# Copying the turned mask out of PSUM on ScalarE in a graph-attention kernel

**Profile.** One profiled execution on the slowest core, in us unless ns is written; L12 is line 12 of the kernel. 1 busy time (PEld: TensorE's weight loads), 2 busy tenths in 40 slices (PEclk: granted clock), 3 DMA queues, 4 the chain that ended last, 5 costly groups with the idle time before them and its releaser, 6 DMA issues.

```text
span 356.5 us, 9436 instructions
## 1 busy us (share of the span) xinstructions
PE 339.8 (95%) x2769; PEld 328.1 (92%) x2769; DVE 331.3 (93%) x1067; ACT 310.3 (87%) x1096; POOL 300.6 (84%) x623
## 2 busy tenths in 40 slices
PE   6999999999999999999999999999999999988982
PEld 5888999999999999999999999999999999977960
DVE  2579999999999999999999999999999999999884
ACT  2349999999999999999999999999999999999950
POOL 3858999999989999999999999999899977677761
PEclk9999999999999999999999999999999999999995
DMA  6755343444444445544355455544444333341012
GB/s 197 264 162 180 142 141 120 134 132 128 138 128 162 138 134 161 164 146 141 128 138 156 129 149 165 161 129 130 141 155 142 104 114 120 119 150 59 29 62 88
DMA packets 29753, 48.84 MB, mean 137 GB/s; under 512 B 3588, under 2 KB 8584, under 8 KB 29704
## 3 DMA queue, kind: packets, MB, share of 16 engines
q1 hardware_dynamic: 29264, 47.72, 43.0%
q10 hardware_dynamic: 440, 0.53, 0.4%
HBM read 39.72 MB, written 8.52 MB: 135 GB/s over the span
## 4 chain that ended last, share of the span: by engine, by line
PE 85%; ACT 5%; DVE 4%; DMA 2%; issue 2%; DVEq 0%; POOLq 0%; POOL 0%; ACTq 0%; SPq 0%
PE ps_xl L658 24%; PE ps_xl L683 24%; PE ps_u L708 15%; PE ps_l L679 7%; PE ps_zp L652 7%; PE ps_z L722 2%; PE ps_l L715 2%; DVE logit L522 2%; PE ps_z L735 2%; ACT prob L391 2%; DMA b_all<-in_b_dram 1%; DMA w1T<-in_W1T_dram 1%; ACT expu L420 1%; PE ps_zp L727 1%; ACT lrelu L387 1%
## 5 line engine op out<-in xcount | busy, mean ns | idle before, releaser
L315 POOL TENSOR_SCALAR attn<-prob,rden 128x128 f32<-128x128 f32 x256 | 90.4, 372 | 21.2 <-DVE rden L555 21.2
L329 POOL TENSOR_TENSOR hT_lo<-hT,hT_hi 128x256 fp32r<-128x256 f32 x128 | 91.9, 739 | 10.7 <-ACT hT_hi L396 10.7
L391 ACT ACTIVATE prob<-lrelu,negmax 128x128 f32<-128x128 f32 x256 | 98.9, 387 | 0.2 <-DVE negmax L539 0.2
L522 DVE SCALAR_TENSOR_TENSOR logit<-rows,xl,ps_zp 128x128 f32<-128x128 f32 x256 | 71.2, 338 | 0.0
L708 PE MATMUL ps_u<-attn1T,xl 128*128 128x128 f32 x512 | 67.8, 275 | 0.3 <-DVE hT L534 0.3
L708 PEld LDWEIGHTS ps_u<-attn1T,xl 128*128 128x128 f32 x512 | 62.2, 192 | 0.5 <-DVE hT L534 0.5
L420 ACT ACTIVATE expu<-ps_u,minus_one 128x512 f32<-128x512 f32 x64 | 43.9, 686 | 13.3 <-PE ps_u L708 12.4
L658 PE MATMUL ps_xl<-w_hi,xT_hi 128*128 128x260 f32 x256 | 51.9, 325 | 0.9 <-issue 0.9
L303 POOL TENSOR_TENSOR xT_lo<-xT_sb,xT_hi 128x256 fp32r<-128x256 f32 x64 | 47.9, 748 | 5.4
L496 DVE TENSOR_TENSOR xl<-ps_xl,bias 128x520 f32<-128x520 f32 x64 | 44.7, 698 | 7.7 <-PE ps_xl L658 4.7
L391 ACT ACTIVATION_READ_ACCUMULATOR prob<-lrelu,negmax 128x1 f32 x256 | 47.8, 187 | 0.0
(11 more groups left out here) (81 smaller groups left out, 787.4 us busy)
## 6 DMA issues: line engine op xcount, KB each, us to landing
rows<-score_table SPq DMA_DIRECT2D x64, 256.0 KB, 3.5
xT_sb<-in_xT_dram SPq DMA_DIRECT2D x32, 256.0 KB, 2.8
x_sb<-in_x_dram SPq DMA_DIRECT2D x32, 256.0 KB, 3.5
out_dram<-y_sb SPq DMA_DIRECT2D x32, 256.0 KB, 3.6
adj_sb<-in_adj_dram SPq DMA_DIRECT2D x32, 128.0 KB, 2.7
score_table<-row_sb SPq DMA_DIRECT2D x64, 2.0 KB
w<-in_W_dram SPq DMA_DIRECT2D x1, 512.0 KB, 5.5
w1T<-in_W1T_dram SPq DMA_DIRECT2D x1, 256.0 KB, 3.3
```

Of the source, the lines that this page charges most:

```text
L315: last = nc.gpsimd.tensor_scalar(attn1[:, g % 3, h], prob1[:, g % 2, h], rden1[:, g % 3, h:h + 1], 1.0, ALU.mult, ALU.mult)
L329: nc.gpsimd.tensor_tensor(hT_lo[:, g % 2, heads], hT[:, g % 2, heads], hT_hi[:, g % 2, heads].bitcast(F32), ALU.subtract).then_inc(h_lo_do ...
L391: return nc.scalar.activation(prob1[:, b, h], lrelu1[:, g % 3, h], ACT.Exp, bias=negmax1[:, b, h:h + 1], accum_out=den1[:, b, h:h + 1])
L522: last = nc.vector.scalar_tensor_tensor(logit1[:, g % 2, h], rows[:, g % 3, h], xl[:, g % LR, h // HH, target:target + 1], ps_mask, ALU.ad ...
```

**Old kernel.**

| | before |
|---|---|
| time, median of 3 | 357.78 us |
| the profiled execution, its own time | 358.26 us |
| its span | 356.5 us |
| TensorE busy | 339.8 us, 95% |
| VectorE busy | 331.3 us, 93% |
| ScalarE busy | 310.3 us, 87% |
| GpSimd busy | 300.6 us, 84% |
| chain that ended last | PE 85%, ACT 5%, DVE 4%, DMA 2%, issue 2% |

**Computes.**

```python
def gat_layer(x, mask, W, a_src, a_dst, bias, concat):
    xl = (x @ W).reshape(B, N, H, F)
    asrc = jnp.einsum('bnhf,hf->bnh', xl, a_src)
    adst = jnp.einsum('bnhf,hf->bnh', xl, a_dst)
    e = jax.nn.leaky_relu(asrc[:, :, None, :] + adst[:, None, :, :], 0.2)
    e = jnp.where(mask[..., None], e, -1e9)
    attn = jax.nn.softmax(e, axis=1)
    out = jnp.einsum('bsdh,bshf->bdhf', attn, xl)
    out = out.reshape(B, N, H * F) if concat else out.mean(axis=2)
    return out + bias

mask = (adj > 0) | jnp.eye(N, dtype=bool)[None]
h = jax.nn.elu(gat_layer(x, mask, W1, ..., concat=True))
h = gat_layer(h, mask, W2, ..., concat=False)
out = layernorm(x + h)
```

**Change tried.** ScalarE copies the turned mask from PSUM into a new SBUF tile with three buffers, maskT, right after its copy of the row of source scores. The four logit operations read maskT. TensorE's next mask transpose waits for that copy where it waited for the logits.

```diff
+        maskT = sb("maskT", [P, 3, P], BF16)
...
+        maskT_done = sem("maskT_done")
...
+            def maskT_out(g):
+                act.wait_ge(mask_turned, g + 1)
+                after(act, logit1_done, g - 2)
+                nc.scalar.copy(maskT[:, g % 3], ps_mask).then_inc(maskT_done, 1)
+
...
                 if live(t):
                     row_out(t)
+                if live(t - 3):
+                    maskT_out(t - 3)
                 if live(t - 10):
                     exp2(t - 10)
...
             def logits1(g):
                 dve.wait_ge(rows_in[g % 3], 16 * (g // 3 + 1))
-                dve.wait_ge(mask_turned, g + 1)
+                dve.wait_ge(maskT_done, g + 1)
                 after(dve, lrelu1_done, g - 1)
                 for h in range(H):
                     target = h % HH * HW + F + 1
-                    last = nc.vector.scalar_tensor_tensor(logit1[:, g % 2, h], rows[:, g % 3, h], xl[:, g % LR, h // HH, target:target + 1], ps_mask,
+                    last = nc.vector.scalar_tensor_tensor(logit1[:, g % 2, h], rows[:, g % 3, h], xl[:, g % LR, h // HH, target:target + 1], maskT[:, g % 3],
                                                           ALU.add, ALU.add)
...
             def mask_transpose(g):
-                after(pe, logit1_done, g)
+                after(pe, maskT_done, g)
                 pe.wait_ge(mask_done, g + 1)
```

**Predicted.** The prediction took TensorE, full at 5.04 us a step, to bound the middle of the run, leaving gains only at the draining and filling ends: 357.8 - 0.3 - 0.6 = 356.9 us, between 355.2 and 358.5.

**After the run.** Change in run time: +20.2%.

The kernel after takes 430.80 us (median of six runs, 430.41 to 431.56), the kernel before on the same chips 358.51 us (357.75 to 359.04). The ratio is 1.202, with a 95% interval from 1.2007 to 1.2033: slower by 72.3 us.

A forecast was written before the change was run, and what follows sets the result against it.

The forecast's parts named there:

- TensorE sets the pace; some 55 steps give nothing: Middle of the run: TensorE busy 50.00 of 50 us, 5.04 us a step, so shorter VectorE work saves nothing there.
- 77 ns less for each logit operation: Four logit operations a step on VectorE: 338 ns from PSUM becomes 261 from SBUF, 0.31 us a step less.
- ScalarE's idle time just takes up the copy: Steady part: the added 242 ns copy fits ScalarE's 0.25 us idle a step, filling it from 95% to nearly 100%.
- The two ends give 0.9 us: Draining from 313 us saves 0.3 us over four steps; filling, 20 to 30 us, saves 0.6 over two or three.
- The one slower outcome: Full ScalarE delays prob2T or the exponentials; TensorE waits 0.05 us in each of 55 steps: 360.5 us; slower had chance 0.08.

**Why the prediction was wrong.**

**The main cause.** The prediction was 356.9 us, between 355.2 and 358.5; the kernel took 430.80. A logit operation with both tensors in SBUF waits for the GpSimd operations that read SBUF beside it. It took 338 ns with its mask in PSUM and takes 710 ns from 100 to 300 us with the mask in SBUF. Over the whole run the 256 of them keep VectorE busy for 148.7 us where it was 71.2: 77.5 us more, against 72.3 us more in the time. With the copy kept but aimed at PSUM the operation took 338 ns and the kernel 360.22 us; with the mask in SBUF and GpSimd's three splits turned into memsets, which write and don't read (the numbers of the splits are left out), its median was 341 ns and the kernel took 361.04 us; the same memsets on the kernel before gave 358.52.

The Trainium skill, SBUF — State Buffer, section Who interferes with whom, says that a VectorE instruction with two SBUF inputs contends with a GpSimd instruction that reads SBUF and not with one that only writes. This case's runs agree on both halves: 710 ns beside readers, a median of 341 beside writers. The same section of the Trainium skill calls the shared port pair an exclusive lock. The runs agree, as far as GpSimd's operations on large tiles go: issuing its subtractions as halves, with the same elements, cut the logit operation from 710 to 542 ns and the time from 430.80 to 397.85 us, which a sharing element by element would not do. They don't show it for every GpSimd operation that reads SBUF: its rstd, 700 ns long but on 2 elements a partition, held nothing up (below), and there the measurement decides.

**"TensorE sets the pace; some 55 steps give nothing."** The reading of the kernel before was right (50.00 of 50 us busy at a granted clock of 1.00), but VectorE stood at 49.59 beside it. Four blocked operations add 1.49 us to a step, and VectorE had only 0.04 us of idle time a step to take it up. A step went from 5.04 to 6.45 us and VectorE became the limit, at 50.00 of 50. The chain of waits of the kernel after shows it: one step, from logits to logits, without any other engine's work in it.

```profile
100.81 2.29 DVE logit L531 x4
103.10 0.61 DVE xl L505
103.71 0.34 DVE stats L509
...
104.18 0.39 DVE xl L499
104.57 0.59 DVE negmax L548
105.16 0.32 DVE y_sb L554
...
105.86 0.48 DVE hT L543
106.34 0.12 issue
106.45 0.48 DVE resid L571
106.94 0.18 DVE vareps L518
107.12 2.77 DVE logit L531 x4
```

**"77 ns less for each logit operation."** This is the step that failed, twice over. I took 261 ns as the price of the instruction from SBUF, from the group of operations that make the mask out of adj_sb and mask_table. First, that price doesn't carry over: four logit operations after the change that ran while GpSimd was idle took 344 to 346 ns, no less than the 338 ns from PSUM. The two operations differ in more than the memory (types of input and output, a constant in place of a per-partition scalar); which of these makes the 80 ns was not tried. Second, the price was taken where nothing blocks: from 100 to 300 us the mask operation took 258 to 267 ns, so its mean there was sound, but GpSimd's work beside it is not what it is beside the logits, and the prediction put the neighbour's effect at nothing. The mask operation has two SBUF inputs itself, and over the whole run of the kernel before its durations were already uneven (minimum, median, maximum in ns):

```profile
L513 DVE SCALAR_TENSOR_TENSOR mask<-adj_sb,mask_table x64: 256/260/844, 9.5 to 301.3; 128x128 bf16<-128x128 int32 x64
```

The operation of 844 ns ran beside a GpSimd subtraction and ended 0.15 us after it, in the timeline of the kernel before:

```profile
20.62 0.73 POOL L303 TENSOR_TENSOR xT_lo<-xT_sb,xT_hi 128x256 fp32r<-128x256 f32 x1
20.66 0.84 DVE L513 SCALAR_TENSOR_TENSOR mask<-adj_sb,mask_table 128x128 bf16<-128x128 int32 x1
```

In the steady part it stands in front of attn, where GpSimd is idle or, in every second step, at the end of rstd:

```profile
205.00 0.70 POOL L309 TENSOR_TENSOR rstd<-vareps,minus_half 128x2 f32<-128x2 f32 x1
205.48 0.26 DVE L513 SCALAR_TENSOR_TENSOR mask<-adj_sb,mask_table 128x128 bf16<-128x128 int32 x1
```

It ends 0.04 us after rstd and takes its usual 260 ns, so rstd doesn't hold it; once, at 64.07 us, it ran from start to end inside rstd in 261 ns. Both inputs of rstd lie in SBUF, but they have 2 elements a partition. Why it doesn't block was not tried. The logits stand where GpSimd runs its splits of 128x256 almost without a pause (201.98 to 204.60). The maximum of the mask group, together with one look at what GpSimd does beside the logits at 202 us, would have given the warning before the change was made.

**"ScalarE's idle time just takes up the copy."** Right for the steady part: the copy takes 251 ns (242 expected), and with it aimed at PSUM TensorE was still busy for 50.00 of 50 us. ScalarE did not fill up as forecast: it went from 47.52 to 48.41 of 50 us, where nearly 50 was expected. Over the whole kernel it costs 2.0 us (360.22 against 358.24). Where in the filling and draining it falls was not isolated; ScalarE was at 10.00 of 10 us from 320 to 330 us in that run.

**"The two ends give 0.9 us"**, as VectorE's shorter operations were to speed up the filling and the draining of the pipeline. They give nothing, as there is no shorter operation to gain from. (The draining's share was 0.1 us in each of four steps, which makes 0.4 and not the 0.3 that was added up; it changes nothing.) With GpSimd's splits not reading, the mask in SBUF was 2.5 us slower than the mask in PSUM (361.04 against 358.52).

**The one slower outcome** that the prediction allowed for was ScalarE, full with the copy, keeping TensorE waiting: 360.5 us. The kernel with the copy aimed at PSUM took about that (360.22), but by luck, as TensorE didn't wait in the steady part. Through VectorE's and GpSimd's use of SBUF the time went 70 us further, a way that the prediction didn't name at all.

**What to carry to other kernels.**

Before moving an operand of a VectorE operation from PSUM to SBUF, count its SBUF tensors afterwards: if there are two, look in the timeline at what GpSimd reads in those microseconds, for each such GpSimd operation on a large tile can hold one VectorE operation until it is done. An operand in PSUM is a way to keep the two engines apart. To price an operation by another one, take its minimum and maximum over the whole run along with the mean, and see that the neighbour engines do the same thing beside both.

**What the runs showed of the hardware.**

- The scalar_tensor_tensor operation on 128x128 float32 with a per-partition scalar takes 338 ns with its second tensor in PSUM and 344 ns (four operations of one graph) with both in SBUF and GpSimd idle.
- Beside GpSimd operations that read SBUF tiles of 128x128 or 128x256, one logit operation with both tensors in SBUF gets through for each, and ends about 0.14 us after the GpSimd operation: 0.90 and 0.81 us beside 0.74 and 0.78 us. With the subtractions in 128x128 pieces (474 ns) the mean was 542 ns.
- With one of its tensors in PSUM the same operation took 331 to 344 ns in the whole kernel before, beside the same GpSimd operations.
- A GpSimd operation on 2 elements a partition (rstd, 700 ns) didn't hold up a VectorE operation with two SBUF inputs: 261 ns inside it.
- The cost falls on one side. VectorE's operation more than doubles (338 to 710 ns), GpSimd's subtraction goes from 736 to 778 ns.
- GpSimd's memsets of the same tiles (312 ns each) leave the logit operations at a median of 341 ns, while VectorE's vareps, with one SBUF input, went from 253 to 509 ns in the run with them.
